# Attention with a max pass running ahead: where the max pair stands in TensorE's order

**Profile.** One profiled execution on the slowest core, in us unless ns is written; L12 is line 12 of the kernel. 1 busy time (PEld: TensorE's weight loads), 2 busy tenths in 40 slices (PEclk: granted clock), 3 DMA queues, 4 the chain that ended last, 5 costly groups with the idle time before them and its releaser, 6 DMA issues. The chain is left out here.

```text
span 728.3 us, 18787 instructions
## 1 busy us (share of the span) xinstructions
PE 688.0 (94%) x7867; PEld 267.3 (37%) x7867; DVE 672.5 (92%) x808; ACT 626.4 (86%) x1160; POOL 187.6 (26%) x310
## 2 busy tenths in 40 slices
PE   7779899999999999999999999999999999998876
PEld 4443233333333333333333333333333333345664
DVE  7799899999999999999999999999999999885485
ACT  6549799999999999999999999999999999965245
POOL 7948535555003000300030003000300030121331
PEclk9999999999999999999999999999999999999999
DMA  4001212000000000000000000000000000000002
GB/s 127 9 16 34 44 37 46 20 16 17 16 16 17 16 15 17 16 16 15 17 16 16 16 17 16 17 15 16 17 16 16 17 16 9 8 3 0 2 0 59
DMA packets 50244, 14.92 MB, mean 20 GB/s; under 512 B 45680, under 2 KB 49904, under 8 KB 50160
## 3 DMA queue, kind: packets, MB, share of 16 engines
q1 hardware_dynamic: 50160, 13.72, 8.6%
HBM read 2.29 MB, written 1.05 MB: 5 GB/s over the span
## 5 line engine op out<-in xcount | busy, mean ns | idle before, releaser
L1307 DVE TENSOR_REDUCE mpart<-ps 128x2 f32<-128x1024 f32 x512 | 584.3, 1219 | 14.7 <-PE ps L891 14.4
L690 ACT ACTIVATE probs<-ps 128x512 f32<-128x512 f32 x1024 | 554.2, 595 | 33.8 <-PE ps L956 15.3
L906 PE MATMUL ps<-probs,vt 128*32 128x256 f32 x4096 | 328.1, 392 | 2.2 <-ACT kn_raw L679 2.1
L956 PE MATMUL ps<-qb,kb 64*128 64x256 bf16 x2048 | 204.4, 275 | 5.9 <-DMA qb<-qn_raw 3.8
L891 PE MATMUL ps<-kb,qa 64*128 64x512 bf16 x1024 | 197.5, 383 | 5.9 <-ACT kb L606 3.4
L956 PEld LDWEIGHTS ps<-qb,kb 64*128 64x128 bf16 x2048 | 59.9, 94 | 219.0 <-ACT probs L690 192.3
L906 PEld LDWEIGHTS ps<-probs,vt 128*32 128x32 f32 x4096 | 80.9, 108 | 136.8 <-issue 74.2
L492 POOL CAST qn_raw<-negm 128x8 bf16<-128x8 f32 x32 | 7.0, 219 | 447.6 <-DVE negm L1319 447.6
L891 PEld LDWEIGHTS ps<-kb,qa 64*128 64x128 bf16 x1024 | 50.1, 93 | 48.8 <-DVE mpart L1307 8.6
L523 POOL TENSOR_TENSOR rsum<-first_raw,negone 128x32 f32<-128x32 f32 x7 | 38.0, 5434 | 0.0
L989 PE MATMUL ps<-w,qn_raw 128*128 128x128 f32 x128 | 17.1, 279 | 2.7 <-DVE qn_raw L1398 2.2
(11 more groups left out here) (123 smaller groups left out, 355.9 us busy)
## 6 DMA issues: line engine op xcount, KB each, us to landing
x<-x_dram SPq DMA_DIRECT2D x4, 256.0 KB, 6.3
qb<-qn_raw SPq DMA_TRANSPOSE x64, 2.4
out_dram<-x SPq DMA_DIRECT2D x4, 256.0 KB, 2.3
qa<-qn_raw SPq DMA_TRANSPOSE x62, 2.4
w<-w_dram SPq DMA_DIRECT2D x1, 641.0 KB, 7.7
kb<-kn_raw SPq DMA_TRANSPOSE x32, 2.4
w<-w_dram SPq DMA_DIRECT2D x1, 384.0 KB, 5.7
kc<-k_dram SPq DMA_DIRECT2D x1, 192.0 KB, 2.9
```

What stands on the lines that cost most here:

```text
L690: act.activation(probs[:, j % PROBS, :], ps[:, bank(key), :], ACT.Exp, scale=SCALE).then_inc(ring_used, 1)
L906: last = pe.matmul(ps[32 * h:32 * h + 32, B_OUT, cols], vt[:, 2 * s + half, HQ * quad_of(n) + h, :], probs[:, j % PROBS, half * QW:(half + ...
L956: last = pe.matmul(ps[:, bank(key), half * QW:(half + 1) * QW], kb[rows, 2 * quad_of(n) + h // 2, tile * P:(tile + 1) * P], qb[rows, n % 2 ...
L1307: dve.tensor_reduce(mpart[:, n % 2, t, 2 * pr:2 * pr + 2, j], ps[:, B_PAIR + 2 * pr:B_PAIR + 2 * pr + 2, :], AX.X, ALU.max).then_inc(pair_ ...
```

**Starting point.**

- time, median of 3: 730.12 us
- the profiled execution: time, span: 730.14 us, 728.3 us
- granted TensorE clock, mean: 0.993
- PE busy: 688.0 us (94%)
- VectorE (DVE) busy: 672.5 us (92%)
- ScalarE (ACT) busy: 626.4 us (86%)
- L1307, reduction of a max pair, x512: 584.3 us busy, mean 1219 ns
- L690, exp, x1024: 554.2 us busy, mean 595 ns
- L906, sums, x4096: 328.1 us busy, mean 392 ns
- L956, scores, x2048: 204.4 us busy, mean 275 ns
- L891, max pairs, x1024: 197.5 us busy, mean 383 ns

**Computes.**

```python
x = x + attn_a(layernorm(x))      # 16 heads of width 8, softmax over 2048 keys, rope
x = x + ffn(layernorm(x))
x = x + attn_b(layernorm(x))      # linear attention
x = x + ffn(layernorm(x))
# attn_a, with x of 1 x 2048 x 128, float32:
attn = jnp.einsum('bhnd,bhmd->bhnm', q, k) * scale
attn = jax.nn.softmax(attn, axis=-1)
out = jnp.einsum('bhnm,bhmd->bhnd', attn, v)
```

**Change tried.** In each half step the max pair is issued before the two heads' scores instead of after them. The wait for the queries of the unit that the max pass enters moves with it. Nothing else differs.

```diff
                 if g >= LAG:
                     sums(g - LAG, 0)
-                scores(n, kt, (0, 1))
                 if ahead < UNITS * STEPS:
                     max_scores(ahead, 1)
+                scores(n, kt, (0, 1))
                 if g >= LAG:
                     sums(g - LAG, 1)
-                scores(n, kt, (2, 3))
                 if ahead + 1 < UNITS * STEPS:
                     u = (ahead + 1) // STEPS
                     if (ahead + 1) % STEPS == 0:
                         pe.wait_ge(queries_s[u % 2], turned_by(u, 1))
                     max_scores(ahead + 1, 0)
+                scores(n, kt, (2, 3))
                 for key in beside(n, kt):
                     do_beside(key)
```

**Estimate beforehand.** The prediction took VectorE to pace the attention loop, 512 x 1.13 = 579 us of the 728 us span. No term changed, so 730.1 + 0; it forecast 730.0 us, with a range of 726.5 to 735.0.

**After the run.** New time over old: 1.006, so slower.

The changed kernel takes 734.28 us (median of 5 runs, 733.94 to 735.38), the kernel before 730.01 us beside it: a ratio of 1.006, 95% interval 1.0046 to 1.0075. It is slower by 4.3 us.

The account below looks back on a forecast made before the run.

Parts of the forecast that it names:

- VectorE paces the steady loop, and the swap costs nothing there: Attention stage: VectorE reductions start 1.13 us apart, 579 of 728 us; the swap takes no work away and adds 0.
- Up to 2 us to be won from VectorE's waits for max pairs: VectorE's idle time for max pairs, 14.4 us in 21 waits, bounds the gain; under 2 us expected; faster 0.22.
- The scores come later against VectorE by about 0.5 us, once and not in each half step: Attention half steps: scores start about 0.24 us behind the max pair, some 0.5 us later against VectorE, one time only.
- A late exp could delay the max pair by about as much as before, since the same work stands between the same kinds of waits: Attention loop, ScalarE exps against TensorE max pairs: delay from a late exp about unchanged by the swap.
- The strongest way to the other side: Attention loop: two 1.13 us loops meet in neighbouring TensorE waits; 10 ns more per half step, 5 us, 735 us; slower 0.29.

**Why the prediction was wrong.**

It forecast 730.0 us and no change; the kernel became slower by 4.3 us (734.28 against 730.01 us, ratio 1.0046 to 1.0075). The time lay within the range of 726.5 to 735.0 us, the direction was missed. The range reached so far for the sake of another mechanism, which did not occur (below); that it holds the measured time is luck.

**The main cause.** In the new order the scores start 0.22 us behind their max pair instead of 0.24 ahead, and ScalarE's exps move with them, 0.46 us later against the max pairs. VectorE, with 1.13 us per reduction, paces the loop, so this is free in ordinary half steps. It is paid for at the places where TensorE must wait for ScalarE: when the sums of a finished group are stored and turned, and when attention is turned and projected. There the chain of scores, exps, ScalarE's job and the next matmuls sets the pace, and the max pair now stands in it. VectorE then gets its max pairs 0.42 us later in each stretch with stored sums (18.66 to 19.08 us between stacked maxima) and 0.39 us in each with the projection (19.43 to 19.82). Over the last 23 stretches between stacked maxima, of which 6 hold stored sums and 3 the projection, that is 3.7 of the 4.3 us. With the new order in the last unit of each group of four alone, and the old order at every wait, a stretch with sums took 19.02 us; with the same number of half steps one unit earlier it took 18.66, and the kernel 730.76 us against 730.46 for the one before. What costs is the lag that is carried into the wait.

**VectorE paces the steady loop, and the swap costs nothing there: right.** 16 reductions take 18.18 us in both orders, and an ordinary stretch 18.32.

**Up to 2 us to be won from VectorE's waits for max pairs: wrong.** They grew from 14.4 us in 21 waits to 18.0 in 22, about as much as the loop lost.

**The scores come later against VectorE by about 0.5 us, once and not in each half step: right in size, wrong in its consequence.** The 0.46 us are a debt that stands all the time. A max pair ended 0.60 us before VectorE needed it, and this lead is what a wait for ScalarE uses up. Before, the two half steps at the stored sums took 2.62 us instead of 2.26, and the one with the turning 1.69 instead of 1.13. These are 0.92 us of lateness against the 0.60 of lead, with the small rest made good in between, and VectorE idled 0.24. In the changed kernel they are 2.84 and 1.89, 1.34 us of lateness, and it idled 0.64.

**"A late exp could delay the max pair by about as much as before, since the same work stands between the same kinds of waits": this is the step that failed.** It took the order as a ring in which only the sequence counts. That holds while TensorE waits for VectorE. Where it waits for ScalarE, the way from one max pair to the next over ScalarE is longer by the pair's own 0.22 us. The same work was there, but on the chain and no longer beside it. The prediction summed one ordinary half step, and looked at none of the half steps with side work, though the wait of VectorE for max pairs stood among its rows.

**The strongest way to the other side, two loops that hold each other up in every half step for 5 us in all: right in time (735 us), not in kind.** No ordinary stretch grew by more than 0.01 us.

**A lag is paid back slowly.** After a wait TensorE runs its half steps in 1.11 us instead of 1.13 (max pairs at 210.58 and 211.69 in the changed kernel), so 0.02 us are made good in each, and about 0.24 more at each stacked maximum (an ordinary stretch is 18.32 us, 16 times 1.13 is 18.08). With the new order in the third unit of each group of four alone, TensorE was level again after nine half steps, one stacked maximum among them. Where the wait comes right behind the new order, there is no such time. Putting scores first again only at the 20 half steps next to the waits therefore gave nothing back in the loop (430.44 us over the 23 stretches against 430.42, and 426.72 before): the exps in front of the store come from scores one half step earlier. The reverse, the max pair first at these 20 alone, cost 1.26 us there.

TensorE did not mend the order by itself. The Trainium skill, in "TensorE: Matmul & The Clock Gate", Part 3 on packing small matmuls, states that matmuls start and end in the order of the program, while weight loads can be pulled ahead of matmuls in flight. The trace agrees: the scores' weight loads now begin at 400.76, beside the max pair of 400.75, but their matmuls not before 400.98.

**What stays open.** The loop explains 3.7 of 4.3 us; the interval of the ratio is 3.4 to 5.5 us, so the rest may be noise. In a profile it lies ahead of the 9th stacked maximum and behind the last. The 9th came at 196.1 to 199.4 us in the eight profiles, at 198.97 in the kernel before and at 198.45 and 198.42 in the two of the changed kernel. In one profile of the changed kernel the end took 1.2 us more, with a granted clock of 0.75 and 0.82 in two windows; in a second profile the clock was 1.00 there and the end took 102.55 us, against 102.61 before. Windows with a low clock between 640 and 652 us were in four of the seven profiles of kernels that have the new order somewhere (the changed kernel counted twice), and not in the one of the kernel before. Whether the order makes them likelier was not settled. The mean clock of whole executions shows no difference: 0.992 to 0.995 in ten of the changed kernel, 0.991 to 0.995 in 24 of the one before. The kernel with the new order in the last unit of four was slower by 3.75 us in the medians (0.36 to 0.74%), where its loop shows 2.2. In its one profile, which has a low-clock stretch (0.66), the end took 1.6 us more; whether that holds for its other runs is not shown.

**What to carry to other kernels.**

When an engine serves two others in a fixed order, an exchange of two of its jobs can be free in the steady loop and still cost at each irregular step. Sum the path from one job of the pacing engine to its next at the steps with side work too, over each engine that is waited for there, and ask whether the exchanged job stands on that path or beside it. To find where such a cost comes from, move the new order about in time. The half step at which a wait shows need not be the one that causes it.

**What the runs showed of the hardware that was not expected.**

TensorE had more speed than the steady trace tells: it seemed busy all the time at 1.13 us per half step, and ran them in 1.11 when it had fallen behind. In the changed kernel the weight loads of the scores were busy for 125.0 us in all instead of 59.9, at the same mean of 94 ns, since they now spread beside the max pair (four take 0.32 us from 400.76, where four took 0.11 before) and overlap one another less:

```profile
L956 PEld LDWEIGHTS ps<-qb,kb 64*128 64x128 bf16 x2048 | 125.0, 94 | 47.7 <-issue 7.1
L891 PEld LDWEIGHTS ps<-kb,qa 64*128 64x128 bf16 x1024 | 49.6, 93 | 221.9 <-DVE mpart L1307 168.9
```

That looks like a gain or a cost, and the ordinary stretch of 18.32 us shows it is neither. The last row also tells in whose wait TensorE now stands in the steady loop: for VectorE before the max pair, where before the waits were put down to ScalarE before the scores.
